# Eight chained stages: layer normalisations of each following stage placed in the stage in front, output stored by chunks

### What is the reference?

```python
x = L0_attn_a_x
x = x + softmax_attention(layernorm(x))      # 16 heads of 8
x = x + experts_top2(layernorm(x))           # 8 experts, width 256
x = x + selective_scan(layernorm(x))         # adds its own input (residual), normalises it once more
x = x + experts_top2(layernorm(x))
x = x + linear_attention(layernorm(x))       # softmax of q over features, of k over tokens
x = x + experts_top4(layernorm(x))           # 16 experts, width 64, and a shared one
x = x + gated_linear_attention(layernorm(x))
x = x + experts_top4(layernorm(x))
```

```python
residual = x
xn = (x - mu) * rsqrt(var + 1e-5) * norm_g + norm_b
x_ssm, z = split(xn @ in_proj.T)
x_ssm = silu(conv4(x_ssm))                   # causal, 4 taps
delta = softplus(dt(x_ssm)); h = scan(exp(delta * A), delta * x_ssm * B)
```

### What was edited?

- Each stage gets two norms: `ln`, its own, and `following`, that of the next stage. Norm tiles and semaphores belong to the core now, and semaphores of the coming norm survive the clearing between stages.
- In the last chunk of the expert stages e1, e2 and m1 the norm of chunks 0 to 2 of the next stage is done completely: statistics, root, scaling, turn and copy to `xnT`, one step of one chunk per expert, with one PSUM bank (7). The next stage does chunk 3 alone.
- In the tails of the other four stages the statistics, root and scaling of chunk 0 are done; the turn stays in the expert stage.
- Linear and gated attention use `ChunkNorm` (power of -0.5 on GpSimd) in place of `LayerNorm`. Their products over chunks 0 to 2 stand ahead of chunk 3's turn; in linear attention chunk 0 of q and v as well, and K products signal chunk by chunk.
- In the scan the products of convolution weights move from GpSimd to VectorE, the norm with its two factors becomes `MergedNorm`, and `xnT` has four columns on the left.
- In expert stages ScalarE's SiLU table load and, in the top-4 stages, the rounding of the experts' weights come after the copy of chunk 0.
- The last stage stores each chunk of `x` once it is complete; the final block only waits.

```diff
-    def clear_sems(self):
+    def clear_sems(self, kept):
-        self.nc.clear_and_free_semaphores(self.stage_sems)
+        self.nc.clear_and_free_semaphores([s for s in self.stage_sems if s not in kept])
         self.nc.all_engine_barrier()
-        self.stage_sems = []
+        self.stage_sems = list(kept)
...
     def turn(self, pe, c):
         nc, core = self.core.nc, self.core
+        if c and c < self.early:
+            pe.wait_ge(self.T_ready, c)
         for k in range(TPC):
             pe.wait_ge(self.normed, c * TPC + k + 1)
...
+class MergedNorm(ChunkNorm):
...
+    def root(self, pool, c):
+        part = slice(c * TPC, (c + 1) * TPC)
+        pool.wait_ge(self.var_ready, 2 * (c + 1))
+        self.core.nc.gpsimd.tensor_tensor(self.factors[:, :, part], self.var[:, :, part], self.powers[:],
+                                          ALU.pow).then_inc(self.rooted, 1)
...
 softmax_attention, VectorE, over g:
                 line.mark(nc.vector.tensor_tensor(xs, xs, core.ps[:, g, :].rearrange("p (k d) -> p k d", d=P), ALU.add))
+                if g == 0:
+                    line.wait(dve)
+                    following.stat_rows(dve, 0)
+            following.norm_rows(dve, 0)
...
 experts_top2, GpSimd, TensorE, ScalarE and VectorE:
-            for c in range(NC_):
+            for c in range(1, NC_):
                 ln.root(pool, c)
+            for c in range(following.early):
+                following.root(pool, c)
...
+                elif e in range(4, 4 + following.early):
+                    following.turn(pe, e - 4)
                 down(n - 1)
...
+                elif e in range(4, 4 + following.early):
+                    following.copy_turned(act, e - 4)
...
-            ln.stat_rows(dve, 0)
-            ln.norm_rows(dve, 0)
...
+                if c + 1 == NC_:
+                    if e in range(2, 2 + following.early):
+                        following.norm_rows(dve, e - 2)
+                    if e in range(1, 1 + following.early):
+                        dve.wait_ge(added, e * E0 * TPC)
+                        following.stat_rows(dve, e - 1)
...
 selective_scan, GpSimd, TensorE and VectorE:
-            root(0)
-            core.loaded(pool, "in_proj", "conv_w")
-            for k in range(DCONV):
-                nc.gpsimd.tensor_tensor(w_conv[:, k, :], w["in_proj"][:, 0:DI], w["conv_w"][:, k, :],
-                                        ALU.mult).then_inc(w_scaled, 1)
...
-            turn(0)
             convolve(0, 0, range(DCONV))
             convolve(0, 1, range(DCONV))
-            turn(1)
+            ln.turn(pe, NC_ - 1)
...
-            for c in range(2):
-                stat_rows(c)
-                norm_rows(c)
+            for k in range(DCONV):
+                nc.vector.tensor_tensor(w_conv[:, k, :], w["in_proj"][:, 0:DI], w["conv_w"][:, k, :],
+                                        ALU.mult).then_inc(w_scaled, 1)
+            ln.stat_rows(dve, NC_ - 1)
+            ln.norm_rows(dve, NC_ - 1)
             for d in range(ND):
                 gate_x(0, d)
-            for c in range(2, NC_):
-                stat_rows(c)
-                norm_rows(c)
...
             finish(NC_ - 1)
+            following.stat_rows(dve, 0)
             add_out(NC_ - 1)
+            following.norm_rows(dve, 0)
...
 linear_attention, TensorE and VectorE:
-            ln.tensor(pe)
...
+            for c in range(NC_ - 1):
+                find_k(c)
+            find_qv(0)
+            ln.turn(pe, NC_ - 1)
+            find_k(NC_ - 1)
+            for g in range(1, NC_):
+                find_qv(g)
...
+            ln.stat_rows(dve, NC_ - 1)
+            ln.norm_rows(dve, NC_ - 1)
+            shift_q(0)
+            dve.wait_ge(k_done, NC_)
...
+                if t == 2 * TPC - 1:
+                    dve.wait_ge(added, TPC)
+                    following.stat_rows(dve, 0)
+            following.norm_rows(dve, 0)
...
 experts_top4, SyncE, GpSimd, TensorE, ScalarE and VectorE:
+                if c and not following:
+                    store_out(sp, c - 1)
+            if not following:
+                store_out(sp, NC_ - 1)
...
+                if c + 1 == NC_ and u in range(2, 2 + EARLY):
+                    following.root(pool, u - 2)
...
+                if c + 1 == NC_ and u in range(5, 5 + EARLY):
+                    if u == 5:
+                        pe.wait_ge(probs_copied, NC_)
+                    following.turn(pe, u - 5)
                 down(g)
...
+                if c + 1 == NC_ and u in range(6, 6 + EARLY):
+                    following.copy_turned(act, u - 6)
...
+                if c + 1 == NC_:
+                    if u in range(3, 3 + EARLY):
+                        following.norm_rows(dve, u - 3)
+                    if u in range(2, 2 + EARLY):
+                        dve.wait_ge(added, u - 1)
+                        following.stat_rows(dve, u - 2)
...
 gated_linear_attention, TensorE and VectorE:
-            ln.tensor(pe)
...
+                    if n == NC_ - 1:
+                        ln.turn(pe, NC_ - 1)
...
-            ln.vector(dve)
+            ln.stat_rows(dve, NC_ - 1)
+            ln.norm_rows(dve, NC_ - 1)
...
+                if g == 0:
+                    dve.wait_ge(added, 1)
+                    following.stat_rows(dve, 0)
+            following.norm_rows(dve, 0)
...
 the norms and the final block:
+                 "s": MergedNorm(core, "ln_s", (4, 5), NC_ - 1, 7, core.w["norm_g"], core.w["norm_b"]),
+                 "l": ChunkNorm(core, "ln_l", (0,), NC_ - 1, 7),
+                 "g": ChunkNorm(core, "ln_g", (0,), NC_ - 1, 7),
...
-                sp.dma_start(out[0].rearrange("(t p) d -> p t d", p=P), core.x[:]).then_inc(out_stored, 16)
-                sp.wait_ge(out_stored, 16)
+                sp.wait_ge(out_stored, 16 * NC_)
```

More of the change, by code:

```diff
@@ L40 @@
 LEVELS = 7
+LEFT = 4
 class Line:
@@ L223, with __init__ @@
 class ChunkNorm:
[L226 to L229, removed]
+    def __init__(self, core, name, banks, early=0, early_bank=None, gain=None, shift=None):
+        self.core, self.src, self.out, self.outT = core, core.x, core.xn, core.xnT
+        self.banks, self.early, self.early_bank = banks, early, early_bank
+        self.gain, self.shift = gain, shift
+        self.high = self.low = None
         def sb(n, shape):
-            return ctx.enter_context(nc.sbuf_tensor(f"{name}_{n}", shape, F32))
+            return core.sb(f"{name}_{n}", shape)
         self.stats = sb("stats", [P, NT, 6])
@@ L238, in __init__, with open_sems, bank @@
         self.rstd = sb("rstd", [P, NT])
[L239 to L245, removed]
+        self.name = name
+    def open_sems(self):
+        sem, name = self.core.sem, self.name
+        self.power_set = sem(f"{name}_power_set")
+        self.var_ready = sem(f"{name}_var_ready")
+        self.rooted = sem(f"{name}_rooted")
+        self.normed = sem(f"{name}_normed")
+        self.turned = sem(f"{name}_turned")
+        self.T_ready = sem(f"{name}_T_ready")
+        self.x_cut = sem(f"{name}_x_cut")
+        self.sems = [self.power_set, self.var_ready, self.rooted, self.normed, self.turned, self.T_ready, self.x_cut]
+    def bank(self, c):
+        return self.core.ps[:, self.early_bank if c < self.early else self.banks[c % len(self.banks)], :]
     def stat_rows(self, dve, c):
@@ L293, in cut_rows, with __init__, stat_rows, set_power @@
         dve.wait_ge(self.T_ready, c + 1)
-        self.core.nc.vector.tensor_tensor(self.low[:, cols], self.core.ps[:, self.banks[c % len(self.banks)], :],
-                                          self.high[:, cols].bitcast(F32), ALU.subtract).then_inc(self.x_cut, 1)
-def softmax_attention(core):
+        self.core.nc.vector.tensor_tensor(self.low[:, cols], self.bank(c), self.high[:, cols].bitcast(F32),
+                                          ALU.subtract).then_inc(self.x_cut, 1)
+class MergedNorm(ChunkNorm):
+    def __init__(self, core, name, banks, early, early_bank, gain, shift):
+        super().__init__(core, name, banks, early, early_bank, gain, shift)
+        self.var = core.sb(f"{name}_var", [P, 2, NT])
+        self.powers = core.sb(f"{name}_powers", [P, 2, TPC])
+        self.factors = core.sb(f"{name}_factors", [P, 2, NT])
+    def stat_rows(self, dve, c):
+        nc, line = self.core.nc, self.core.dve_line
+        part = slice(c * TPC, (c + 1) * TPC)
+        for t in range(c * TPC, (c + 1) * TPC):
+            line.mark(nc.vector.bn_stats(self.stats[:, t, :], self.src[:, t, :]))
+        line.wait(dve)
+        for t in range(c * TPC, (c + 1) * TPC):
+            line.mark(nc.vector.bn_aggr(self.mv[:, t, :], self.stats[:, t, :]))
+        line.wait(dve)
+        nc.vector.tensor_scalar(self.var[:, 0, part], self.mv[:, part, 1], EPS, None, ALU.add).then_inc(self.var_ready, 1)
+        nc.vector.tensor_scalar(self.var[:, 1, part], self.mv[:, part, 1], 1.0 + EPS, EPS * EPS, ALU.mult,
+                                ALU.add).then_inc(self.var_ready, 1)
```

(99 more changed lines are left out.)

113 lines of the change are left out of this document (52 added, 61 removed).

### What did one profiled run look like?

One profiled execution on the slowest core, in us unless ns is written; L12 is line 12 of the kernel. 1 busy time (PEld: TensorE's weight loads), 2 busy tenths in 40 slices (PEclk: granted clock), 3 DMA queues, 4 the chain that ended last, 5 costly groups with the idle time before them and its releaser, 6 DMA issues. The chain is left out here.

```text
span 1751.0 us, 24117 instructions
## 1 busy us (share of the span) xinstructions
PE 1542.9 (88%) x8528; PEld 772.8 (44%) x8528; DVE 1398.6 (80%) x2396; ACT 928.4 (53%) x1758; POOL 390.9 (22%) x424
## 2 busy tenths in 40 slices
PE   7899999999999998599997888768997789776798
PEld 3111111111111111388852333327886567566577
DVE  6999999999999992476648999996666478489674
ACT  3188888888888888332236566643222422321231
POOL 3200000000000000000027888850000124232243
PEclk7599999999999999799998999998999889898799
DMA  3341000000001001000002222210000012100122
GB/s 109 118 122 33 28 22 23 23 23 23 22 28 32 29 4 49 8 1 1 1 1 78 68 67 66 70 40 1 1 1 1 1 56 92 49 1 1 50 90 82
DMA packets 41185, 66.36 MB, mean 38 GB/s; under 512 B 11374, under 2 KB 18335, under 8 KB 40344
## 3 DMA queue, kind: packets, MB, share of 16 engines
q1 hardware_dynamic: 41064, 64.82, 12.1%
HBM read 57.02 MB, written 6.88 MB: 36 GB/s over the span
## 5 line engine op out<-in xcount | busy, mean ns | idle before, releaser
L828 DVE TENSOR_REDUCE row_max<-ps 128x1 f32<-128x1024 f32 x512 | 601.0, 1219 | 33.6 <-PE ps L633 17.4
L751 ACT ACTIVATE probs<-ps 128x512 f32<-128x512 f32 x1024 | 529.1, 603 | 126.8 <-PE ps L648 126.4
L648 PE MATMUL ps<-q_stack,k_stack 51*128 51x512 bf16 x1024 | 346.1, 386 | 8.7 <-ACT probs L751 6.7
L633 PE MATMUL ps<-k_stack,q_stack 48*128 48x512 bf16 x1024 | 325.0, 402 | 20.3 <-DVE row_max L828 10.6
L665 PE MATMUL ps<-probs,v_head 128*16 128x512 f32 x2048 | 269.6, 599 | 0.0
L633 PEld LDWEIGHTS ps<-k_stack,q_stack 48*128 48x128 bf16 x1024 | 58.5, 95 | 367.8 <-DVE row_max L828 341.8
L1359 PE MATMUL ps<-s_hc,ident 128*128 128x512 f32 x256 | 138.5, 626 | 49.4 <-DVE s_hc L1663 44.4
L986 ACT ACTIVATE e_gate<-ps 128x512 f32<-128x512 f32 x128 | 76.2, 597 | 192.2 <-PE ps L220 192.2
L1276 POOL TENSOR_TENSOR s_dbx<-s_dx,s_b_rows 128x512 f32<-128x512 f32 x128 | 159.4, 1270 | 35.6 <-DVE s_h L1654 35.0
L1654 DVE TENSOR_TENSOR_SCAN s_h<-ps,s_state,s_dbx 128x512 f32<-128x512 f32 x128 | 156.7, 1264 | 5.2 <-POOL s_dbx L1276 3.5
L1021 DVE TENSOR_TENSOR e_hidden<-e_gate,ps 128x512 f32<-128x512 f32 x128 | 87.8, 687 | 60.5 <-PE ps L220 47.4
(11 more groups left out here) (360 smaller groups left out, 2001.3 us busy)
## 6 DMA issues: line engine op xcount, KB each, us to landing
s_b_rows<-s_b_dram SPq DMA_DIRECT2D x64, 256.0 KB, 3.2
m_spread<-m_probs_dram SPq DMA_DIRECT2D x128, 128.0 KB, 3.0
q_stack<-q_parts_dram SPq DMA_DIRECT2D x30, 96.0 KB
k_stack<-k_parts_dram SPq DMA_DIRECT2D x30, 96.0 KB
w_w<-w_dram SPq DMA_DIRECT2D x1, 2048.0 KB, 7.8
o_dram<-o_sb SPq DMA_DIRECT2D x64, 32.0 KB
q_stack<-q_parts_dram SPq DMA_DIRECT2D x30, 64.0 KB
k_stack<-k_parts_dram SPq DMA_DIRECT2D x30, 64.0 KB
```

Of the source, the lines that this page charges most:

```text
L633: last = nc.tensor.matmul(core.ps[:, 2 * b + r, :], qst[buf][0:KROWS, u * P:(u + 1) * P], kst[buf][0:KROWS, key:key + CH], start=True, sto ...
L648: nc.tensor.matmul(core.ps[:, S_BANK + n % S_RING, :], kst[buf][HALF:ROWS, kt * P:(kt + 1) * P], qst[buf][HALF:ROWS, c * CH:(c + 1) * CH], ...
L751: nc.scalar.activation(probs[:, us % RING, c * CH:(c + 1) * CH], core.ps[:, S_BANK + n % S_RING, :], ACT.Exp).then_inc(exp_done, 1)
L828: nc.vector.tensor_reduce(mx[:, u, b:b + 1], core.ps[:, 2 * b:2 * b + 2, :], mybir.AxisListType.XY, ALU.max).then_inc(max_done, 1)
```

### How long did it take before?

| what | us |
|---|---|
| median of 3 runs (1752.79 to 1757.83) | 1756.3 |
| the profiled execution, its own time | 1752.69 |
| its span in the profile | 1751.0 |
| busy: TensorE / VectorE / ScalarE / GpSimd | 1542.9 / 1398.6 / 928.4 / 390.9 |
| first instruction of VectorE in expert stage e1, scan, e2 | 733.3, 895.8, 1186.0 |
| the same in linear attention, m1, gated attention | 1347.5, 1396.2, 1513.9 |
| last addition to `x` ends | 1745.0 |
| period of one expert in e1 and e2, of one unit in m1 and m2 (last chunk) | 4.53, 2.27 |

### Did it help?

The edit saved 1.6% of the run time.

| | before | after |
|---|---|---|
| median, us | 1754.55 (1751.35 to 1757.83) | 1726.77 (1725.38 to 1729.74) |
| span of the profiled execution, us | 1751.0 | 1728.0 |
| busy: TensorE / VectorE / ScalarE / GpSimd | 1542.9 / 1398.6 / 928.4 / 390.9 | 1539.1 / 1394.3 / 922.2 / 395.9 |

The ratio is 0.9844, 95% interval 0.9819 to 0.9868: 27.8 us less by the medians. Busy times hardly moved, so the gain is waiting that is gone.

A forecast was written before the change was run, and what follows sets the result against it. Expert stages were taken as bound by TensorE, and normalisation before a stage's first product as paid in full. Gross gains of 34.5 us less 6.7 us added gave net 28: 1756.3 - 28 = 1728 us, range 1718 to 1738.

The forecast's parts named there:

- the two attention stages gain because three chunks arrive ready: Linear and gated attention: with only one chunk left to normalise, turn and copy, 12 us and 10 us less.
- in linear attention the maximum over K would start 6.8 us after the stage's start: Linear attention: norms start at 1347.48; the maximum over K was to move from 1364.89 to about 1354.3.
- The query work behind the maximum: Linear attention: query work was to move forward too, within a gain of 12 us in all.
- early norms cost the top-4 stage 2.9 us: Top-4 expert stage: added turns and VectorE work, with VectorE lagging in units of 2.27 us, were to cost 2.9 us.
- the top-2 stages pay 1.9 us each: Top-2 expert stages: added turns and VectorE work slightly over its idle time were to cost 1.9 us each.
- the entries of the expert stages gain 2.0, 1.5, 0.9 and 1.2 us: Four expert stages' entries: statistics and root vanish behind the tail's adds, row scaling stays; 5.6 us together.
- the scan gains 4.5 us: Scan: convolution starts only 1.9 us earlier, but dx and the first scan were expected 4.5 us earlier.
- the last store saves 2.4 us: Kernel's end: the final store takes 5.5 us for 1 MB; a quarter was to land 2.4 us sooner.

### Why was the prediction right, and which of its steps were not?

The time (27.8 us less by the medians) came out as forecast (28 less), but steps of it were off in both directions. The main cause of the outcome is that normalisation no longer stands, in full, between a stage's start and its first products. In linear and gated attention the changed kernel takes 13.5 and 9.2 us less up to the first full use of the projections. The four expert stages start from rows scaled already in the tail in front; with that alone undone the kernel took 1737.14 us, 10.4 more, of which the traces show about 9 at the four entries. The scan's first scan comes 4.3 us sooner after the stage in front, and the last store ends 3.3 us sooner. The two top-2 expert stages (e1 and e2) paid 1.8 and 1.5 us for it, and the first top-4 stage (m1) 9.

- **That the two attention stages gain because three chunks arrive ready** came out in its sum (22 forecast, 22.8 measured) and not in its reason. With both stages normalising in place, chunk by chunk, nothing was done early for them, and they still took 11.0 us less than before; the kernel took 1729.29 us. The step that the forecast lacked is this split. 5.2 of the 11.0 us lie behind the maximum over K, which took 23.03 us to the context product before and 17.82 with the norms early or in place alike. No norm stands there; both kernels have chunk 0's query and value products ahead of the maximum, which fits, though it was not undone alone. 3.9 us are a shorter normalisation on VectorE, 9.98 us in place of 11.95 in each stage, and 1.8 the order of turns and first products with a table load less. The early work gave 11.8 us more and cost 10.4 in the two expert stages that carry it. So moving these norms to the stage in front earned about 1.4 us by the traces and 2.5 by the medians, whose ranges overlap: no gain is shown. With the cost in m1 brought down (below) the kernel took 1721.91 us, 7.4 less than with the norms in place, and those ranges do not overlap (1718.52 to 1724.85 against 1725.37 to 1729.88).
- **That in linear attention the maximum over K would start 6.8 us after the stage's start** was too early: it took 9.1, so the maximum gained 8.3 us and not 10.6. The last chunk's turn was done at 1345.53, but its copy stood behind the load of a table and the exponential of the queries in ScalarE's order. The query work behind the maximum was worth 5.2 us where the forecast had about 1.4, and made up for it: the agreement of the sum (12 and 13.5) is luck. In ScalarE's timeline of the changed kernel:

```profile
1345.13 0.58 ACT L1813 COPY l_v_tok<-ps 128x512 f32<-128x512 f32 x1 [10.23 <-PE ps L1757]
1345.73 1.28 ACT L1809 ACT_TABLE_LOAD   x1
1347.03 0.63 ACT L1809 ACTIVATE l_q_tok<-l_q_tok 128x512 f32<-128x512 f32 x1
1347.56 0.57 ACT L301 COPY xnT<-ps 128x512 f32<-128x512 f32 x1
```

  The Trainium skill, page "ScalarE: Activation LUTs", section "What ACT_TABLE_LOAD costs", measures about 1283 ns for the load itself; the row's 1.28 us agrees. With a drain it puts the whole switch at about 2.66 us; here the next activation starts 1.30 us after the load does.
- **That early norms cost the top-4 stage 2.9 us** was mis-sized: its last chunk, from m1's third addition to `x` to its last, took 28.71 us instead of 19.73. The forecast counted busy time on TensorE and VectorE and left out GpSimd's order. There a root that waits for VectorE's statistics stood ahead of the next gate's scaling, for which VectorE waits, so the waits form a circle: 5.46 us a unit instead of 2.27. With the roots one unit later, and nothing else changed but what follows them, the stretch took 23.23 us and the kernel 1721.91. So 5.5 us came from the order. The other 3.5 were not separated: they hold the work, 2.7 us of waits for statistics that GpSimd still had, and row scalings that took up to 3.12 us instead of 1.11 while GpSimd scaled a gate. The Trainium skill, page "Trainium Architecture — The Big Picture", section "Inside one NeuronCore", says that each engine has an instruction stream of its own and that they synchronize only through semaphores. The trace agrees: GpSimd stood still three times, 8.7 us in all, until VectorE had the statistics that the root waits for.
- **That the top-2 stages pay 1.9 us each** was right: 1.84 and 1.52. There is no GpSimd step in their experts, so no circle.
- **That the entries of the expert stages gain 2.0, 1.5, 0.9 and 1.2 us** was too low for three and too high for one: 2.8, 2.9, 0.6 and 2.2. From the last addition in front to the first multiplication e1 and e2 fell from 11.6 to 8.7 or 8.8 us, since the scaling of rows, which the forecast left at the entry, fits into the tail too: in e2 it ends at 1180.61, and TensorE comes to the turn at 1181.09.
- **That the scan gains 4.5 us** was right: the first scan comes 4.3 us sooner after the last addition of e1 than it did.
- **That the last store saves 2.4 us** was 0.9 too little: 3.3. With one store put back the kernel took 1729.62 us and its end came 6.64 us after the last addition started, against 3.41. From issue to end the store took 5.52 us for 1 MB and takes 2.69 for a quarter, 2.8 less. The Trainium skill, page "DMA: Bandwidth & Descriptors", section "Anatomy of one DMA — SWDGE (gpsimd) path", fits a transfer on that other path by about 2.0 us plus bytes over 436e3; by it a quarter of 1 MB would save an estimated 1.8 us. These stores are issued by SyncE, and the measured 2.8 decides here.

So the agreement of the sum is partly luck. Between the two traces the gain is 23.0 us, 4.8 short of the terms' sum: m1's last chunk lost 6.1 us more than forecast, the other chunks of m1 and m2 lost 4.1 us where the forecast had nothing, and entries, linear attention, store and the rest together came 5.4 us better. That the medians still differ by 27.8 is the spread between executions: the profiled one of after is 3.0 us above its median, the one of before 1.9 below.

What stays open is where those 4.1 us come from. m2 took 103.4 us from first multiplication to last addition before and 106.1 after, with hardly changed instructions, and 103.4 to 104.5 in the four experiments. Its second chunk took 24.9 us before and 27.3 in the changed kernel; GpSimd waited there 8.3 us for transfers of probabilities, 5.0 before, and the granted clock was 0.94 against 1.00. With one store put back it took 26.2, and m1's second chunk, in a stage without stores, varied between 24.9 and 26.7 us. So the stores are not needed for it; the cause was not isolated.

### What carries over to other kernels?

Before moving work into another stage's idle time, write down each engine's order and look for circles: an instruction that waits for engine A, placed ahead of one for which A waits, makes both idle, whatever their busy shares say. Placing it one unit later took 5.5 of 28.7 us off the stretch here. And test early work against the simpler remedy, the same norm in place but chunk by chunk: here that kernel kept 11.0 of the two stages' 22.8 us without any cost elsewhere, and only with the circle opened was the early work clearly ahead of it.

### What did the runs show of the hardware?

In m1's last chunk, from its third addition to `x` to its last, GpSimd was busy 13.04 of 28.71 us and TensorE 22.55, yet both were waited for. TensorE's clock fell there too. The windows of that stretch (length, then busy time of each engine, granted clock, share and rate of transfers), changed kernel first, then the one with roots one unit later:

```profile
1473.01:1501.72 28.71, 22.55 (x126) 18.14 (x124) 14.39 (x48) 5.74 (x10) 13.04 (x11) 0.94 0.23 74
```

```profile
1472.05:1495.28 23.23, 20.46 (x126) 16.86 (x124) 17.15 (x49) 5.85 (x10) 13.15 (x11) 1.00 0.28 91
```

After a pause of 2.9 us in which TensorE waited for VectorE (up to 1488.81), its 512-column products took 0.63 us instead of 0.39 for about 3 us, the lower of its two levels (1.2 and 2.4 GHz), and the granted clock of the stretch is 0.94 (0.94 as well in the two experiments with the same order); with the circle opened it stayed at 1.00. A wait thus also made the products behind it slower.
